# Output projection tiles and operand sums placed between the w1/w2 units of a fused attention and FFN layer

### What does this kernel compute?

```python
xn = layernorm(x)                              # x: (4, 4096, 1024)
# attention
q, k, v = split(xn @ Wqkv + bqkv, 3)
q = q / norm(q); k = k / norm(k)
kv = sum(k * v, axis=-2)                       # one row for a whole sequence
att = (q * kv) @ Wout + bout
# FFN, hidden size 4096
h = silu((xn @ w1.T) * w1_s) * ((xn @ w2.T) * w2_s)
h = gelu((h @ h1.T) * h1_s)
h = gelu((h @ h2.T) * h2_s)
out = x + att + (h @ w3.T) * w3_s
```

### Which lines change?

The eight output projection weight units now stand in the ring behind w1/w2 units 8 to 15 of the first tile, one behind each, and TensorE multiplies a unit's two output tiles there. The PSUM places are reordered to match. VectorE adds bias and x to the two tiles at the end of the same unit. The operand sums of the first tile are taken behind units 8, 9, 11 and 15, one quarter each.

```diff
+WO_FROM = 8
@@ ring_order
             ring.add(("w1", t, u))
             ring.add(("w2", t, u))
-        if t == 0:
-            for s in range(2):
-                for u in range(4):
-                    ring.add(("wo", s, u))
+            if t == 0 and u >= WO_FROM:
+                ring.add(("wo",) + divmod(u - WO_FROM, 4))
@@ psum_order
             use(("w2", t, n), "BCDA"[(2 * n + 1) % 4])
-        if t == 0:
-            for n in range(2 * DC):
-                use(("wo", 0, n), "BCDA"[n % 4])
+            if t == 0 and n % 2 and n // 2 >= WO_FROM:
+                m = n - 1 - 2 * WO_FROM
+                use(("wo", 0, m), "BCDA"[m % 4])
+                use(("wo", 0, m + 1), "BCDA"[(m + 1) % 4])
@@ TensorE, end of a unit in hidden1
+                    if t == 0 and u >= WO_FROM:
+                        attention_out(*divmod(u - WO_FROM, 4))
...
-            def attention_out():
-                for s in range(2):
-                    for u in range(4):
...
+            def attention_out(s, u):
...
                 hidden1(t)
-                if t == 0:
-                    attention_out()
@@ VectorE, gate
-                    if upper and j % 4 == 3:
-                        q = j // 4
-                        if t == 0 and q < 2:
-                            continue
-                        if t == 1 and q == 0:
+                    sums = {8: 0, 9: 1, 11: 2, 15: 3} if t == 0 else {3: 0, 7: 1, 11: 2, 15: 3}
+                    if upper and j in sums:
+                        if t == 1 and j == 3:
                             for m in range(8):
                                 ve.wait_ge(s_ot[m], 32)
                         ve.wait_ge(s_A, v + 1)
-                        for qq in ((0, 1, 2) if t == 0 and q == 2 else (q,)):
-                            for m in range(1, 5):
-                                t_sum(m, t, 0, qq)
+                        for m in range(1, 5):
+                            t_sum(m, t, 0, sums[j])
+                    if t == 0 and upper and j >= WO_FROM:
+                        attention_out(2 * (j - WO_FROM))
-            def attention_out():
-                for n in range(2 * DC):
+            def attention_out(first):
+                for n in range(first, first + 2):
                     ve.wait_ge(s_wo, n + 1)
                     ve.wait_ge(s_xo[n % 4], 16 * (n // 4 + 1))
...
                 gate(t)
-                if t == 0:
-                    attention_out()
```

More of the change, by code:

```diff
@@ L467, in hidden1 @@
                             m.then_inc(s_mm[kind], 1)
-            def attention_out():
-                for s in range(2):
-                    for u in range(4):
[L472 to L484, removed]
+                    if t == 0 and u >= WO_FROM:
+                        attention_out(*divmod(u - WO_FROM, 4))
+            def attention_out(s, u):
+                w = landed(pe, ("wo", s, u))
+                for jo in range(2):
+                    n = s * DC + 2 * u + jo
+                    p = PLACE[("wo", 0, n)]
+                    room(("wo", 0, n))
+                    for kc in range(DC):
+                        if u == 0 and jo == 0:
+                            pe.wait_ge(s_qk, s * DC + kc + 1)
+                        for h in range(2):
+                            m = pe.matmul(wide(p, h), w[:, kc * 256 + jo * 128:kc * 256 + (jo + 1) * 128],
+                                          rows(qbuf[s], kc)[:, h * 512:(h + 1) * 512],
+                                          start=(kc == 0), stop=(kc == DC - 1))
+                    m.then_inc(s_wo, 1)
             def product(k, G, w, first):
```

### Where does the old version spend its time?

How to read it: one execution, slowest core, us unless ns; L and a number is a source line. 1 busy time by engine, 2 the same in 40 slices (tenths; PEclk the granted TensorE clock), 3 DMA queues, 4 the chain that set the end, 5 groups by cost and what they waited for, 6 DMA issues and landing times.

```text
span 2727.3 us, 31253 instructions; the slowest of 8 cores (2717.6 to 2727.3 us)
## 1 busy us (share of the span) xinstructions
PE 2598.5 (95%) x11872; PEld 1162.4 (43%) x11872; DVE 1050.8 (39%) x1125; ACT 500.8 (18%) x581; POOL 211.5 (8%) x404
## 2 busy tenths in 40 slices
PE   2899999999599999999999999999999999999999
PEld 0333444444244444444444444444444444444444
DVE  2366703343233333533333532223333344333354
ACT  1455452110011111111111001111111111111110
POOL 0000000000000000000000010000000000000000
PEclk9999999999799999999999999999999999999999
DMA  7355434445945555555555894435445554555575
GB/s 164 83 117 108 93 62 93 78 75 103 224 73 90 91 84 84 90 86 93 85 85 86 166 174 77 78 62 80 83 84 91 87 93 82 85 89 85 93 133 115
DMA packets 76752, 266.39 MB, mean 98 GB/s; under 512 B 8640, under 2 KB 8768, under 8 KB 76352
## 3 DMA queue, kind: packets, MB, share of 16 engines
q0 software_dynamic: 57600, 209.74, 47.5%
q1 hardware_dynamic: 19008, 54.65, 7.3%
HBM read 455.20 MB, written 18.87 MB: 174 GB/s over the span
## 4 chain that ended last, share of the span: by engine, by line
PE 91%; DMA 4%; DVE 2%; ACT 1%; issue 1%; SPq 0%; DVEq 0%; ACTq 0%
PE ps L498 63%; PE ps L464 16%; PE ps L440 10%; DMA part_fm<-blk 3%; DMA blk<-x_fm 2%; PE ps L408 1%; DVE blk L735 1%; ACT blk L564 1%; ACT blk L583 0%; DVE blk L691 0%; DVE blk L689 0%; PE ps L422 0%; SPq L338 0%; DVE blk L747 0%; DVE blk L673 0%
## 5 line engine op out<-in xcount | busy, mean ns | idle before, releaser
L498 PE MATMUL ps<-blk,ring 128*128 128x512 f16 x8064 | 1745.5, 380 | 24.5 <-DVE blk L774 15.8
L498 PEld LDWEIGHTS ps<-blk,ring 128*128 128x128 f16 x8064 | 789.4, 98 | 980.6 <-issue 33.4
L464 PE MATMUL ps<-blk,ring 128*128 128x512 f16 x2048 | 442.5, 379 | 1.5 <-DVE tb L809 0.9
L440 PE MATMUL ps<-blk,ring 128*128 128x512 f16 x1280 | 291.4, 386 | 27.4 <-DVE blk L691 20.8
L464 PEld LDWEIGHTS ps<-blk,ring 128*128 128x128 f16 x2048 | 200.3, 98 | 243.5 <-issue 2.4
L318 POOL DMA_DIRECT2D ring<-h_t x256 | 135.2, 528 | 1492.6 <-PE ps L498 1256.1
L852 DVE TENSOR_TENSOR tb<-ps,ta 128x512 f32<-128x512 f32 x72 | 49.7, 691 | 413.5 <-PE ps L498 413.5
L440 PEld LDWEIGHTS ps<-blk,ring 128*128 128x128 f16 x1280 | 125.6, 99 | 188.0 <-issue 42.7
L861 DVE TENSOR_TENSOR ring<-ring 128x2048 f16<-128x2048 f16 x72 | 88.2, 1225 | 181.9 <-PE ps L498 181.9
L619 ACT ACTIVATE blk<-ps,cst 128x512 f16<-128x512 f32 x64 | 44.1, 689 | 549.9 <-PE ps L498 549.8
L809 DVE TENSOR_TENSOR tb<-ps,tb 128x512 f32<-128x512 f32 x72 | 49.8, 691 | 190.5 <-PE ps L498 190.5
(11 more groups left out here) (45 smaller groups left out, 859.8 us busy)
## 6 DMA issues: line engine op xcount, KB each, us to landing
ring<-h_t POOLq DMA_DIRECT2D x256, 512.0 KB, 6.0
ring<-w_t POOLq DMA_DIRECT2D x96, 512.0 KB, 6.5
blk<-x_fm SPq DMA_DIRECT2D x48, 512.0 KB, 9.8
ring<-wqkv_t POOLq DMA_DIRECT2D x40, 512.0 KB, 5.8
part_fm<-blk SPq DMA_DIRECT2D x16, 512.0 KB, 10.5
blk<-part_fm SPq DMA_DIRECT2D x32, 256.0 KB, 19.5
out_fm<-blk SPq DMA_DIRECT2D x32, 256.0 KB, 13.0
ring<-wout_t POOLq DMA_DIRECT2D x8, 512.0 KB, 5.3
```

What stands on the lines that cost most here:

```text
L440: m = pe.matmul(wide(p, h), w[:, kc * 256 + jo * 128:kc * 256 + (jo + 1) * 128], rows(xn, kc)[:, h * 512:(h + 1) * 512], start=(kc == 0), ...
L464: m = pe.matmul(wide(p, h), w[:, kc * 256 + jo * 128:kc * 256 + (jo + 1) * 128], rows(xn, kc)[:, h * 512:(h + 1) * 512], start=(kc == 0), ...
L498: m = pe.matmul(bank(k, G), w[:, kc * 128:(kc + 1) * 128], chunk(OPERAND[layer][k], kc), start=(first and kc == 0), stop=(kc == 15), skip_ ...
```

### How long did it take before?

| | before |
|---|---|
| time, median of 3 runs | 2729.89 us (2729.69 to 3144.2) |
| the profiled execution's own time | 2729.1 us |
| its span on the slowest core | 2727.3 us |
| spans of the eight cores | 2717.6 to 2727.3 us |
| TensorE busy | 2598.5 us (95%) |
| VectorE / ScalarE busy | 1050.8 us (39%) / 500.8 us (18%) |
| TensorE's granted clock, mean of the cores | 0.987 to 0.993 |
| chain of work that ended last | TensorE 91%, DMA 4%, VectorE 2% |
| its DMA part | `part_fm<-blk` 3%, `blk<-x_fm` 2% |

### What was expected?

TensorE was taken to bound w1/w2, and x-buffer transfers the output projection behind it. 35.7 us of stage time plus 2.2 us of low clock less 2.5 us of new waits gave 35 us: 2729.9 to 2695 us, range 2687 to 2706.

### Faster or slower?

Faster: a run takes 1.4% less time than it did.

| | before | after |
|---|---|---|
| time, median of four runs each | 2729.79 us | 2692.74 us |
| the profiled execution's own time | 2729.1 us | 2691.44 us |
| its span on the slowest core | 2727.3 us | 2689.5 us |
| spans of the eight cores | 2717.6 to 2727.3 us | 2687.2 to 2689.5 us |
| TensorE busy | 2598.5 us (95%) | 2590.6 us (96%) |

The ratio of after to before is 0.9864, 95% interval 0.9841 to 0.9886: 37 us, 1.4% faster.

What follows compares the result with a forecast made beforehand.

Steps and rivals of the forecast that it cites:

- TensorE bounds w1/w2; in the output projection the four x buffers set the pace: w1/w2 keeps TensorE busy 54.79 of 55.30 us; behind it, storing and reloading four x buffers paces the output projection.
- 256 matmuls at full rate cost 55.6 us, 35.7 us go: Output projection: its matmuls move between w1/w2 units, none removed, so 35.7 of the stage's 91.3 us go.
- The low clock behind the stage, 2.2 us: The 14 us just behind the output projection ran at clock 0.84; full clock there saves 2.2 us.
- New waits of 1 to 3 us, 2.5 us in the sum: Operand sums before tile sums hold the next buffer about 0.6 us at the first unit, 2 us before the first group.
- The transfers fit among the weights: 170 GB/s, under the 228 reached before: Each 20.7 us unit moves 3.5 MB, about 170 GB/s; four buffers give a transfer pair 41 us.
- The strongest way to the other side, every unit waiting for x tiles at a low clock: Slowed transfers make every unit wait, clock 0.79 over the second half; loses the gain and 15 us more, 2745 us.

### Why was the prediction right?

The forecast was 2695 us (2687 to 2706) and no more than 2%; the kernel took 2692.74 us, 37 us or 1.4% faster.

The main cause of the gain is that the output projection, in a stage of its own, waited for the transfers of the x tiles (each buffer is summed into, stored and loaded again), and that between w1/w2 units it does not. The stage took 91.3 us for 55.3 us of matmuls. With the x loads left out and every matmul in its old place it took 57.3 us, and the kernel 2692.39 to 2694.76 us, as fast as the changed kernel; with the operand sums moved alone the stage stayed at 91.1 us and the kernel took 2728 us.

Point by point:

- *TensorE bounds w1/w2; in the output projection the four x buffers set the pace.* Right as to what is waited for: in the stage TensorE sat idle 30.9 us (six waits from 0.2 to 15.75 us), and its matmuls took some 5 us longer than at full clock. The whole stage lies on the path that sets the end, so its 36 us count in full. Four buffers coming round are only part of it, though. On that path of the kernel before, from the second tile sum to the first group, 69.2 of 82.1 us are six stores, one behind another, because the sync engine issues its transfers in order and holds a store back behind a load that waits for an earlier store. Half a store, 5.25 us a tile, and the round over four buffers, 5.1 us, lie too near each other, and to the 5.5 us measured, for these runs to tell them apart.
- *256 matmuls at full rate cost 55.6 us, 35.7 us go.* They cost 8 x 6.91 = 55.3 us, 36.0 us go.
- *The low clock behind the stage, 2.2 us.* 1.9 us: the first 1820 products of the groups took 394.90 us before and 392.98 us after.
- *New waits of 1 to 3 us, 2.5 us in the sum.* 3.6 us: 1.02 us behind unit 8, where 0.6 was said, and 2.54 us before the first group, where 2 was said. Each is one gate product, four operand sums and one tile sum (two before the first group) on VectorE in a row, and between two VectorE instructions that depend on one another the chain also shows 0.1 us or so, which the sum of the durations left out.
- *The transfers fit among the weights: 170 GB/s, under the 228 reached before.* 167 GB/s over 80 us, and no tile sum waits for an x tile any more. The argument from GB/s gave the right answer, but it is not the one that decides; the other one given, that four buffers leave a store and a load 41 us, is. A store and a load together take no less than before (10.3 and 10.1 us, against 10.5 and 8.6); a tile is now due every 10 us, and four buffers can deliver one every 5.4 us. With the x loads left out, the DMA engines were busy 1.00 at 224 GB/s without a wait in the matmuls.
- *The strongest way to the other side, every unit waiting for x tiles at a low clock.* It did not come: the clock is 1.00 from 544 to 726 us, which takes in all the moved tiles and the start of the groups. The 15 us that this way was to cost beyond the gain were not worked out from any row.

The sum 36.0 + 1.9 - 3.6 = 34.3 us, with 0.5 us for a wait that the twelve sums in one place had caused before, stands against 37.8 us between the two profiled spans. The 3 us left lie outside the changed stretch: 1.1 us before w1/w2 (the slowest core is another one in the two traces) and the rest in later groups, most of it at the start of the second tile's (its first 1820 products took 397.8 us before and 396.0 us after, waits included). No run tells whether the change causes them.

The moved operand sums had their part, though not by themselves. With the output tiles spread and the sums left in their old places the kernel took 2699.93 us: the twelve sums behind unit 11, 14.7 us in a row, kept VectorE from the tile sums of that unit, TensorE waited 4.33 us for the PSUM place, and behind that wait the clock was lower (0.84 over 9 us).

The Trainium skill says in "Perfetto Trace Analysis", section Optimization Strategy, that a kernel whose most-contended engine changes over time may gain from interleaving its regimes. This case's traces agree: TensorE was 0.99 busy in one stage and idle for 30.9 of 91.3 us in the next, and laying one among the other shortened the two together from 313.0 to 280.1 us.

### What carries over to other kernels?

A stage that turns buffers over (compute, store, load again) has a pace of its own, which its transfers set: the round of one buffer over the number of buffers, or what the queue that issues the transfers in order lets through, whichever is slower. The chain that ended last shows which of them it follows. Where that pace is slower than the engine that should be busy, put its tiles among work that needs few transfers, no closer together than that pace; the most to be had is the stage's length less its compute time at full clock. Move the other work of the engine that frees the buffers apart at the same time: a burst harmless before can hold up the interleaved tiles.

### What was not expected of the hardware?

- A DMA share of 1.00 is not by itself a wait. Without x loads, a stretch of 28.7 us had all DMA engines busy at 224 GB/s while TensorE worked without a gap at clock 1.00. The same share (0.96, 228 GB/s) went with a TensorE that was busy for 31.79 of 62 us in the kernel before.
- Half the bytes did not halve a transfer in this busy stage: 512 KB stores took 10.5 us and 256 KB ones 6.9 us; loads took 8.6 and 6.3 us.
- A wait costs more than its length, since TensorE's clock goes to the lower of its two levels (1.2 of 2.4 GHz) for a while: behind a 4.33 us wait (output tiles spread, operand sums in their old places), 32 matmuls took 8.46 instead of 7.07 us, and behind one of 7.18 us (operand sums moved alone), 16 took 5.32 instead of 3.61 us. After the waits of 1.02 and 2.54 us in the changed kernel the clock stayed at 1.00, but with the sums in their old places a wait of 2.53 us before the first group was followed by 27 us at a mean of 0.94. Even there it was so on six cores only: on cores 3 and 6 the clock stayed at 1.00 behind a wait of the same length. So the length of the wait does not decide alone, and what else does the runs do not show. The Trainium skill says in "TensorE: Matmul & The Clock Gate", section HAM oscillation — how this bites in real kernels, that DMA waits between batches of matmuls put the array back to its cold clock; the waits of 4.33 and 7.18 us agree as to the clock, though what TensorE waited for in both was VectorE.
